# Local attention inside a token-routing block: the half-swapped queries and keys come from a transfer instead of a second projection, and ScalarE normalises one local step of four

### Which function is being tuned?

```python
def rotate_half(x):
    x1, x2 = jnp.split(x, 2, axis=-1)
    return jnp.concatenate([-x2, x1], axis=-1)

def local_mha(x, ln_g, ln_b, w_qkv, w_lo):      # x is (2, 512, 128), INNER is 1024
    ...
    qkv = xn @ w_qkv.T
    q, k, v = jnp.split(qkv, 3, axis=-1)
    ...
    q = q * cos + rotate_half(q) * sin
    k = k * cos + rotate_half(k) * sin
    ...
    sim = jnp.einsum('bhnqd,bhnkd->bhnqk', bq, bk) * DIM_HEAD ** (-0.5)
    sim = jnp.where(allow[None, None], sim, NEG)
    attn = jax.nn.softmax(sim, axis=-1)
    out = jnp.einsum('bhnqk,bhnkd->bhnqd', attn, bv)
    ...
    return out @ w_lo.T
```

### What does the change do?

A piece now covers a whole batch of 512 tokens, so a unit has four pieces instead of eight. TensorE projects each piece once. ScalarE copies it from PSUM to SBUF (`plain`), and four transfers issued by SyncE write it with its blocks of 32 partitions exchanged in pairs (`swapped`), one piece's exchange at a time. VectorE then multiplies both by sine and cosine in place, each 512 columns wide, and GpSimd adds them in two parts. Both buffers are rings of three. Of every four local steps ScalarE normalises the fourth, GpSimd the other three. The weights `qr` and `kr` are gone from the load; two of the weights' transfers share one semaphore.

```diff
-ROPE_PIECES = LOCAL_PIECES = 8
+ROPE_PIECES = LOCAL_PIECES = 4
+ROPE_RING = 3
-START_AT = [None, None, None, None, 0, 1, 2, 4]
-SECOND_AT = [5, 6, 7, 9, 10, 11, 13, 15]
-PIECES_AT = [1, 3, 5, 7, 9, 11, 13, 15]
+START_AT = [None, None, 0, 1]
+SECOND_AT = [3, 6, 9, 12]
+PIECES_AT = [0, 4, 8, 12]
-LOCAL_READ_LAG, ADD_LAG, ROUTED_READ_LAG = 2, 3, 1
+READ_LAG, SCALE_LAG, ADD_LAG = 1, 4, 5
...
         half_blocks[at].append((1, kind, *which))
-        half_blocks[at + lag].append((0, "read", *which))
-        if lag == LOCAL_READ_LAG:
-            half_blocks[at + ADD_LAG].append((0, "add", *which))
+        half_blocks[at + READ_LAG].append((0, "read", *which))
+        if local:
+            for part in range(2):
+                later = part if which[0] else 0
+                half_blocks[at + SCALE_LAG + later].append((0, "scale", *which, part))
+                half_blocks[at + ADD_LAG + 2 * later].append((0, "add", *which, part))
...
+def act_normalises(i):
+    return STEPS[i][0] < LOCAL_UNITS and i % 4 == 3
...
+        plain = [w_1f[:, 0:S], w_1f[:, 2 * S:3 * S], ropes[0]]
+        swapped = [w_1f[:, S:2 * S], w_1f[:, 3 * S:4 * S], ropes[1]]
...  SyncE
+            for k in range(ROPE_PIECES * LOCAL_UNITS):
+                sp.wait_ge(*read_out(PROJ_NO[k // ROPE_PIECES, k % ROPE_PIECES]))
+                if k >= 1:
+                    sp.wait_ge(f1["swapped"], 16 * 4 * k)
+                for r in range(4):
+                    sp.dma_start(swapped[k % ROPE_RING][r * 32:(r + 1) * 32, :],
+                                 plain[k % ROPE_RING][(r ^ 1) * 32:(r ^ 1) * 32 + 32, :]).then_inc(f1["swapped"], 16)
...  TensorE, proj
-                        q, r = ("q", "qr") if piece // 2 % 2 == 0 else ("k", "kr")
-                        t0 = piece // 4 * S + piece % 2 * QS
-                        tokens = y[:, t0:t0 + QS]
-                        mm(slot(n)[:, 0:QS], WF(q)[:, f], tokens)
-                        mm(slot(n)[:, QS:S], WF(r)[:, f], tokens).then_inc(f1["proj"], 1)
+                        mm(slot(n), WF("qk"[piece % 2])[:, f], half(y, piece // 2)).then_inc(f1["proj"], 1)
...  VectorE
-                    V.tensor_tensor(ropes[r % 2], slot(PROJ_NO[u, piece]),
-                                    C("rope")[:, piece % 2 * S:(piece % 2 + 1) * S], ALU.mult)\
-                        .then_inc(f1["projc"], 1)
+                def scale(u, piece, part):
+                    k = ROPE_PIECES * u + piece
+                    if part == 0:
+                        dve.wait_ge(f1["swapped"], 16 * 4 * (k + 1))
+                    t = (swapped, plain)[part][k % ROPE_RING]
+                    V.tensor_tensor(t, t, C("rope")[:, (1 - part) * S:(2 - part) * S], ALU.mult).then_inc(f1["scale"], 1)
...  ScalarE
+                def local(u, piece):
+                    k = ROPE_PIECES * u + piece
+                    act.wait_ge(f1["proj"], projected_no(u, piece))
+                    if k >= ROPE_RING:
+                        act.wait_ge(f1["rope"], 2 * (k - ROPE_RING + 1))
+                    A(plain[k % ROPE_RING], slot(PROJ_NO[u, piece]), ACT.Identity).then_inc(f1["projca"], 1)
...
+                def normalise(i):
+                    m = step_keys(*STEPS[i][::2])
+                    act.wait_ge(f1["rec"], i // 2 + 1)
+                    p = p_t[i % PROBS][:, 0:m]
+                    A(p, p, ACT.Identity, scale=prec[:, i % 8:i % 8 + 1]).then_inc(f1["nrma"], 1)
...  GpSimd
+                def rope(u, piece, part):
+                    k, b = ROPE_PIECES * u + piece, piece // 2
+                    x = [t[k % ROPE_RING][:, part * QS:(part + 1) * QS] for t in (plain, swapped)]
+                    if part == 0:
+                        pool.wait_ge(f1["scale"], 2 * (k + 1))
...
+                    if piece % 2 == 0:
+                        c0 = b * NW * 128 + part * 2 * QS
                         for h in range(2):
                             r = slice(h * W, (h + 1) * W)
+                            dst = qbd[u % 2][r, c0:c0 + 2 * QS].rearrange("p (w h q) -> p h w q", h=2, q=W)[:, h]
+                            last = P.tensor_tensor(dst, x[0][r].rearrange("p (w q) -> p w q", q=W),
+                                                   x[1][r].rearrange("p (w q) -> p w q", q=W), ALU.add)
+                            link(last)
+                        last = P.engine_nop()
                     else:
+                        c0 = b * S + part * QS
+                        last = P.tensor_tensor(kk[u % 2][:, c0:c0 + QS], x[0], x[1], ALU.add)
+                    last.then_inc(f1["rope"], 1)
```

More of the change, by code:

```diff
@@ L74 @@
 L1F_LOADS = 16 * 3
+L2_LOADS = 16 * 2
 L0_COLS = {"WQ": 128, "WK": 128, "WV": 128, "WO": 128, "gate": 8, "w1": 2048, "w3": 2048, "w2": 1024,
@@ L79 @@
 L1X_COLS = {"WQ": 128, "WK": 128, "WV": 128, "WO": 128}
[L80 removed]
+L1F_COLS = {"q": IN1, "k": IN1, "vo": 2 * IN1, "gqk": 2 * G * IN1, "gvo": 2 * G * IN1}
 L2_COLS = {"WQ": 128, "WK": 128, "WV": 128, "sw1": 256, "sw3": 256, "sw2": 256,
@@ L218, in l1f_schedule, with piece @@
     before = []
-    def piece(at, kind, which, lag):
+    def piece(at, kind, which, local=False):
         if at is None:
             before.extend([(kind, *which), ("read", *which)])
-            if lag == LOCAL_READ_LAG:
-                before.append(("add", *which))
+            before.extend((x, *which, part) for x in ("scale", "add") for part in range(2))
             return
         half_blocks[at].append((1, kind, *which))
-        half_blocks[at + lag].append((0, "read", *which))
-        if lag == LOCAL_READ_LAG:
-            half_blocks[at + ADD_LAG].append((0, "add", *which))
+        half_blocks[at + READ_LAG].append((0, "read", *which))
[4 more added lines that the diff above has]
+                half_blocks[at + ADD_LAG + 2 * later].append((0, "add", *which, part))
     for u in range(LOCAL_UNITS):
@@ L234, in l1f_schedule @@
         for p, at in enumerate([START_AT, SECOND_AT][u] if u < 2 else PIECES_AT):
-            piece(None if at is None else first + at, "proj", (u, p), LOCAL_READ_LAG)
+            piece(None if at is None else first + at, "proj", (u, p), True)
     last = UNIT_FIRST[LOCAL_UNITS - 1]
@@ L241, in l1f_schedule @@
             at = UNIT_FIRST[u - 1] + (FIRST_ROUTED_AT if u == LOCAL_UNITS else ROUTED_PIECES_AT)[p]
-            piece(at, "proj", (u, p), ROUTED_READ_LAG)
+            piece(at, "proj", (u, p))
     hot = 0
@@ L250, in l1f_schedule @@
                 hot += 1
-            piece(at, "gather", (group * len(GATHER_SETS) + k, "gather"), ROUTED_READ_LAG)
+            piece(at, "gather", (group * len(GATHER_SETS) + k, "gather"))
         for k in range(len(FLIP_SETS)):
             at = quads[2 + k] + FLIP_AT if group else last + FIRST_FLIPS_AT[k]
-            piece(at, "flip", (group * len(FLIP_SETS) + k, "flip"), ROUTED_READ_LAG)
-        piece(quads[1] + NULLS_AT if group else last + FIRST_NULLS_AT, "nulls", (group, "nulls"), ROUTED_READ_LAG)
+            piece(at, "flip", (group * len(FLIP_SETS) + k, "flip"))
+        piece(quads[1] + NULLS_AT if group else last + FIRST_NULLS_AT, "nulls", (group, "nulls"))
         ended = UNIT_END[LOCAL_UNITS + QUADS * (group + 1) - 1] - 1 + OUT_LAG
         if group < GROUPS - 1:
-            piece(ended + 2, "resflip", (group, "resflip"), ROUTED_READ_LAG)
+            piece(ended + 2, "resflip", (group, "resflip"))
             half_blocks[ended + BACK_LAG].append((1, "back", group))
     for c in range(B):
-        piece(UNIT_FIRST[UNITS - 1] + CIB_AT[c] + 4, "cib", (c, "cib"), ROUTED_READ_LAG)
+        piece(UNIT_FIRST[UNITS - 1] + CIB_AT[c] + 4, "cib", (c, "cib"))
     half_blocks[CLEAR_AT].append((1, "clear", 0))
@@ L309, with normalised @@
                 for x in SCHEDULE[:SCHEDULE.index(("out", LOCAL_UNITS))])
+def act_normalises(i):
+    return STEPS[i][0] < LOCAL_UNITS and i % 4 == 3
+def normalised(i):
+    by_act = sum(act_normalises(j) for j in range(i + 1))
+    return i + 1 - by_act, by_act
 def reader(u, piece):
@@ L314, in reader @@
         return {"gather": "scalar", "cib": "scalar", "flip": "vector", "nulls": "vector", "resflip": "vector"}[piece]
-    return "vector" if u < LOCAL_UNITS or piece == 1 else "scalar"
+    return "vector" if u >= LOCAL_UNITS and piece == 1 else "scalar"
 READ_OUT = [(reader(*x), sum(reader(*p) == reader(*x) for p in PIECES[:i + 1])) for i, x in enumerate(PIECES)]
@@ L344, in build @@
         w_1x = sb("w_1x", [128, L1X_N])
-        w_1f = sb("w_1f", [128, L1F_N])
+        w_1f = sb("w_1f", [128, BEFORE_W + L1F_N])
         w_2 = sb("w_2", [128, L2_N])
@@ L375, in WF @@
             a, n = L1F_AT[name]
-            return w_1f[:, a:a + n]
+            return w_1f[:, BEFORE_W + a:BEFORE_W + a + n]
         def W2(name):
@@ L454, in build @@
         assert 3 * NR * NQ + (PROBS - 4) * 130 <= T
-        assert 2 * S + len(FLIPS) * 128 <= L1F_AT["vo"][0]
+        assert 2 * S + len(FLIPS) * 128 <= BEFORE_W + L1F_AT["vo"][0]
         null_out = null_sel[:, 0:T]
```

(69 more changed lines are left out.)

6 lines of the change are left out of this document (1 added, 5 removed).

### What did one profiled run look like?

The page is one execution under the profiler, slowest core; times in us unless marked ns, Lnnn a source line. Parts: engine busy times, 40 slices in busy tenths (PEclk is TensorE's granted clock), DMA queues, the critical chain, the costliest instruction groups (busy, mean ns, idle before and its releaser), DMA issues.

```text
span 769.3 us, 13503 instructions
## 1 busy us (share of the span) xinstructions
PE 676.9 (88%) x4397; PEld 494.6 (64%) x4397; DVE 416.2 (54%) x1218; ACT 388.3 (50%) x1206; POOL 328.7 (43%) x519
## 2 busy tenths in 40 slices
PE   6998899988897789999999899999999899868872
PEld 3554344444465577778887689898888654457772
DVE  3663979857625577787887444544434252361112
ACT  3555344445544356776554465555556444524541
POOL 0000234310001288888888256767667200006761
PEclk9999999999999899999999999999999999979997
DMA  9910111100000000000000000000000000026873
GB/s 376 407 56 1 56 55 55 55 1 1 3 1 1 1 0 1 2 2 1 2 1 1 2 1 1 2 2 2 2 1 2 0 1 0 2 99 229 255 250 109
DMA packets 11173, 39.17 MB, mean 51 GB/s; under 512 B 2032, under 2 KB 4088, under 8 KB 10464
## 3 DMA queue, kind: packets, MB, share of 16 engines
q1 hardware_dynamic: 9632, 35.29, 12.5%
q0 software_dynamic: 1472, 3.02, 1.4%
HBM read 34.93 MB, written 3.38 MB: 50 GB/s over the span
## 4 chain that ended last, share of the span: by engine, by line
PE 65%; DVE 12%; POOL 7%; ACT 7%; issue 5%; DMA 3%; SPq 0%; DVEq 0%; POOLq 0%; ACTq 0%
PE ps L729 59%; PE ps L1058 3%; POOL arena L2409 2%; PE ps L841 2%; POOL arena L2424 2%; DMA arena<-token_rows,index 2%; DVE arena L1492 1%; DVE small L1491 1%; ACT ln L2061 1%; ACT ln L2062 1%; POOL ln L2424 1%; POOL arena L2413 1%; ACT arena L2092 1%; ACT arena L2179 1%; ACT arena L2101 1%
## 5 line engine op out<-in xcount | busy, mean ns | idle before, releaser
L729 PE MATMUL ps<-arena 128*128 128x128 f32 (+8 forms) x1028 | 125.0, 321 | 24.0 <-DVE arena L2012 7.9
L729 PEld LDWEIGHTS ps<-arena 128*128 128x128 f32 (+4 forms) x1028 | 98.6, 172 | 49.7 <-issue 12.5
L2424 POOL TENSOR_SCALAR arena<-arena,small 128x128 f32<-128x128 f32 (+1 forms) x160 | 92.3, 588 | 54.6 <-DVE small L1725 52.0
L729 PE MATMUL ps<-arena,w_1f 128*128 128x128 f32 (+3 forms) x416 | 93.4, 359 | 1.5 <-ACT arena L2224 1.0
L2385 POOL TENSOR_TENSOR arena<-arena 128x512 f32<-128x512 f32 x18 | 28.8, 1598 | 131.2 <-DVE arena L1574 131.2
L729 PEld LDWEIGHTS ps<-arena,w_1f 128*128 128x128 f32 (+1 forms) x416 | 65.0, 192 | 19.2 <-issue 14.6
L729 PE MATMUL ps<-y,shared_w 128*128 128x512 f32 x148 | 68.8, 608 | 1.9 <-DVE arena L1546 1.3
L729 PE MATMUL ps<-y,w_1f 128*128 128x256 f32 x256 | 67.0, 388 | 2.1 <-DVE ln L1691 2.1
L2458 POOL DMA_INDIRECT arena<-token_rows,index x23 | 22.4, 973 | 94.2 <-issue 92.4
L1691 DVE TENSOR_TENSOR ln<-ps,const 128x512 f32<-128x512 f32 x64 | 44.0, 687 | 30.9 <-PE ps L729 15.6
L2424 POOL TENSOR_SCALAR ln<-ln,small 128x128 f32<-128x128 f32 (+1 forms) x80 | 46.6, 594 | 22.6 <-DVE small L1725 21.0
(11 more groups left out here) (328 smaller groups left out, 1472.2 us busy)
## 6 DMA issues: line engine op xcount, KB each, us to landing
arena<-in_L SPq DMA_DIRECT2D x23, 514.0 KB, 4.9
w_1f<-in_L1f SPq DMA_DIRECT2D x1, 7168.0 KB, 29.6
arena<-expert_weights SPq DMA_DIRECT2D x8, 512.0 KB, 3.6
shared_w<-in_L SPq DMA_DIRECT2D x1, 2884.0 KB, 13.7
const<-in_const SPq DMA_DIRECT2D x1, 1437.0 KB
token_rows<-z SPq DMA_DIRECT2D x5, 256.0 KB, 2.6
null_sel<-in_null_sel SPq DMA_DIRECT2D x1, 1024.0 KB, 31.6
w_h<-in_hash SPq DMA_DIRECT2D x1, 1024.0 KB, 34.8
```

The source lines that it names most:

```text
L729: return nc.tensor.matmul(o, l, r, start=start, stop=stop, skip_group_check=True)
L2424: P.tensor_scalar(p[:, c0:c0 + m], p[:, c0:c0 + m], r, None, ALU.mult).then_inc(f1["nrm"], 1)
```

### How long did it take before?

| what | value |
|---|---|
| median of 3 runs | 773.6 us |
| the profiled execution's own time | 771.23 us |
| its span | 769.3 us |
| TensorE busy | 676.9 us (88%) |
| VectorE busy | 416.2 us (54%) |
| ScalarE busy | 388.3 us (50%) |
| GpSimd busy | 328.7 us (43%) |

### Faster or slower?

The kernel now needs 4.0% more time.

The changed kernel takes 803.71 us (median of 4 runs, 800.62 to 805.41) against 774.25 us before; the ratio is 1.0395, 95% interval 1.0362 to 1.0428. It is slower by about 30 us, where 757 us had been forecast.

What follows compares the result with a forecast made beforehand. VectorE was to become the limit at 16.7 us per unit, 17.3 us with waits instead of 20: 21 us saved over eight units, less 4 us for the opening, net -17 us from 774.25 us; predicted 757 us, range 746 to 769.

Steps and rivals of the forecast that it cites:

- one projection fewer on TensorE: Local attention: TensorE's projections fall from 67.0 us to 29.8 us, 37.2 us less, 4.7 us per unit.
- the opening: Ahead of the first local score, two exchanges run one after the other with nothing covering them: +4 us.
- the exchange: Local attention, steady running: each lands after some 2.6 us and fits between read and multiplication, three steps later.
- the relief: Local attention: of the 37 us TensorE gives up, 21 us are saved, 2.7 us in each of eight units.
- the unlikely case: Local attention: exchange over 4 us, VectorE stands before most multiplications, 21 us lost, about 790 us; slower by over 0.5%: 0.07.
- ScalarE's new work: Local attention: four normalisations and four evictions of 512 columns add 4 us per unit, 11.8 to 15.8 us.
- VectorE's cost per multiplication: Local attention: eight multiplications per unit stay at 0.687 us each if no cheaper, VectorE at 16.7 us per unit.
- 0.6 us of waits per unit: Local attention: waits of about 0.6 us beside VectorE's 16.7 us, so a unit takes 17.3 us instead of 20.
- its 2.7 us for all eight units: Local attention: each unit falls from 20 to 17.3 us, 2.7 x 8 = 21 us saved.

### Why was the prediction wrong?

The forecast was 757 us, from one projection fewer on TensorE (37 us), of which 21 us were to reach the end before VectorE became the limit, less 4 us for the opening (the first exchanges, which nothing covers). The kernel took 803.7 us against 774.3 us. **The main cause is the exchange of the halves by transfers: with it left out and everything else kept, the kernel takes 787.35 us, 1.014 of the kernel before instead of 1.0395, so it costs 16 us by the medians and 20 us by the ratios.** The rest comes from differences between further runs. The result lies 47 us above the forecast: about 16 us of the exchange (20 less the 4 that were foreseen), 9 us of ScalarE's copies with VectorE's operands in SBUF, 9 us of the coarse pieces, and 13.5 us because the relief was worth 7.5 us instead of 21.

1. *The exchange.* The forecast let it land in 2.6 us, the time of a 256 KB store, and so fit between the read and the multiplication three steps later. The store was one issue. The exchange is four transfers whose issues start 0.54 to 0.68 us apart, the last of which lands 1.98 us after its issue began, and all of it stands behind a copy of 0.64 us: 4.6 us. Three steps last 3.8 us (three sixteenths of a unit of 20.4 us). This is the step that failed first. The prediction did name the consequence, an exchange of over 4 us with VectorE standing before most multiplications and about 790 us, but as the unlikely case, at 0.07 for slower. It had counted one issue where the change has four per piece. VectorE's waits are in the trace, 28.8 us ahead of 21 of the 32 pieces, and with the multiplications and additions moved two steps later, transfers untouched, 12 us of the loss were gone (793.81 us, ratio 1.0241) and the waits down to 11.7 us.

2. *The opening.* Forecast with +4 us. The first masked maximum starts at 276.8 us, 11.5 us later than before, of which some 5 us lie ahead of the stage and are not the change's. With the exchange left out it starts at 271.8 us, 5.0 us earlier. The right sign, and about the size; these 5 us are part of the exchange's 16 to 20.

3. *ScalarE's new work.* The forecast added it up to 15.8 us per unit, below VectorE's 16.7 us, and so as free. Its normalisations are: given back to GpSimd they leave the kernel at 806.2 us, and in the kernel before they gain 5 us (ratio 0.9933). The 32 copies, with what they bring, are not. Each waits in ScalarE's order for the projection, and the evictions for which TensorE's next transposes wait come behind it. Taking the copies out as well and multiplying from PSUM brought 787.35 us to 775.75 us, 9 us by the ratios. A part of this may be GpSimd's: its normalisations took 770 ns beside multiplications with both operands in SBUF and 635 ns with one in PSUM. No run separates the copy's place in ScalarE's order from this. The forecast had held VectorE's cost per multiplication for the whole price of the new operands (0.687 us before, 0.728 us after, which was close).

4. *TensorE's relief.* The sum said 37.2 us of work less: 67.0 us of one group of products against 29.8 us for the 64 records of 512 columns left, at 0.465 us each. Those 64 records were mis-sized. With both products made from PSUM they are busy 35.5 us, 0.555 us each:

```profile
L749 PE MATMUL ps<-y,w_1f 128*128 128x512 f32 x64 | 35.5, 644 | 1.8 <-DVE ln L1713 1.8
```

The larger error is that the busy time of a group isn't the engine's: it overlaps with other groups. Three units of the kernel before, 343.69 to 404.86 us:

```profile
L729 PE MATMUL ps<-y,w_1f 128*128 128x256 f32 x96 | 24.7, 380 | 0.0
L729 PE MATMUL ps<-arena 128*128 128x128 f32 x84 | 13.6, 278 | 0.0
L729 PE MATMUL ps<-arena,w_1f 128*128 128x512 f32 x24 | 10.8, 592 | 0.0
L729 PE MATMUL ps<-arena,null_sel 128*128 128x128 f32 x48 | 9.9, 288 | 0.0
L729 PE MATMUL ps<-arena,ln 128*128 128x128 f32 x36 | 7.1, 279 | 0.0
...
343.69:404.86 61.17, 60.74 (x361) 50.23 (x361) 50.31 (x200) 36.25 (x154) 51.98 (x83) 1.00 0.01 1
```

These five groups alone add up to 66.1 us, in a stretch in which TensorE is busy 60.74 us. By the engine's own total, one projection of 512 columns instead of two of 256, with both products made from PSUM, saved 676.9 - 659.1 = 17.8 us, at nearly the same mean clock (0.965 and 0.957). This compares two arrangements and not the projection alone: within the coarse pieces, the second projection made again added 28.1 us (687.2), and in the fine pieces taking it out saved 12.9 us (664.0).

5. *The pace without a full engine.* The forecast took the largest sum of busy times and 0.6 us of waits per unit, 17.3 us. It was never reached. The longest pieces in the chain of waits (330 to 415 us) come once a unit; the numbers are start and duration. First before, then with one projection and both products from PSUM:

```profile
343.69 5.58 PE ps L729 x20
364.13 5.58 PE ps L729 x20
384.27 5.58 PE ps L729 x20
```

```profile
351.59 5.57 PE ps L749 x18
372.24 5.57 PE ps L749 x18
```

Before, a unit takes 20.4 us with TensorE full. With one projection and both products from PSUM, TensorE is busy 17.2 of 20 us and the unit still takes 20.65 us. In place of the full engine the trace shows a ring of waits. The chain of waits of this run has one turn of it, from the end of the value products to the next transposes:

```profile
378.04 0.46 PE ps L749 x4
...
378.52 0.02 ACT arena L2254
...
378.80 0.39 ACT arena L2234
...
379.32 0.41 PE ps L1078 x2
```

TensorE's products end at 378.50, ScalarE evicts them (L2254) and then the transposes (L2234) that free the bank, and only at 379.32 does TensorE go on: 0.82 us in which a faster TensorE helps nothing. From 295 to 415 us TensorE waited for these evictions 17.2 us (before: 1.7 us):

```profile
PE ps L1078 <- ACT arena L2234: 12.7, 24, 1.7
PE ps L1078 <- ACT arena L2237: 4.5, 7, 1.2
```

The ring is not the whole chain: from 387.62 to 392.49 us, 4.9 us of this unit, the chain runs through VectorE's masked maxima and multiplications, GpSimd's additions and a normalisation before TensorE goes on. No run shortened the ring, so its worth is read from the trace and not tested.

Where the work was split differently, other partners came in. With the second projection alone taken out of the kernel before (769.49 us), GpSimd is busy 17.6 to 17.8 of 20 us and holds 87% of the chain there (375 to 396 us). With ScalarE's normalisations added to that it is 766.75 us, and this is all that the idea is worth without the exchange: 7.5 us, where the normalisations alone gave 5 us and the projection alone 4 us. The forecast also took its 2.7 us for all eight units, though TensorE was busy only 16.71 of 20 us in an early one. Timed from every sixteenth masked maximum to the next, in one execution of each kernel, the first four units took 25.9, 23.2, 20.4 and 22.5 us before and 25.3, 23.3, 19.9 and 23.6 us in this run, which is no gain; the next three took 20.5, 20.0 and 20.2 us before and 19.5, 18.5 and 18.3 us in this run. Nearly all of the relief reached the end in the later units, where TensorE had been full. In the changed kernel's arrangement of four coarse pieces the same arithmetic takes 775.75 us, another 9 us of loss; which of its sides counts (512 columns at once on TensorE, VectorE's pairs of multiplications, or the lags) was not taken apart.

The account in ratios: exchange +0.0255, copies and SBUF operands +0.0115, coarse pieces +0.0122, one projection and shared normalisation -0.0097; the sum is +0.0395, as measured. It closes by its making, as each run is compared with the next; each of the four ratios carries an interval of 0.003 to 0.005 to either side, each difference thus about 0.005 to 0.006 (4 us).

*The clock* may have a share that stays open. The granted clock stands at 0.67 and 0.68 of full from 275 to 315 us, where before it was 1.00. It follows the waits here: TensorE stood from 264.4 to 275.5 us, and the granted clock was 0.50, its lower level of 1.2 GHz, from 270 to 280 us; with the exchange left out it was 0.80 and 0.89 in the two stretches from 275 to 315 us. TensorE kept busy ahead of the first step had the full clock there (1.00 from 265 to 275 us instead of 0.59), but again 0.73 and 0.67 in those two stretches, and its runs took between 797.63 and 809.93 us. What the lower clock costs within the exchange's 20 us is therefore not known. The Trainium skill, "TensorE: Matmul & The Clock Gate", Part 1, gives 1.2 GHz for an idle and 2.4 GHz for a busy TensorE, and the stretches at 0.50 and 1.00 agree.

### What carries over to other kernels?

Price a transfer inside a pipeline from the engine that makes its data to the moment at which its reader may go: copy, every issue one after the other, and landing, against the steps that stand between them in the order. When the fullest engine is relieved, don't take the next sum of busy times for the new pace: look for the ring of waits through two engines (here value product, two evictions, transpose) and for an engine that was already nearly full, and don't put a copy that waits for something into the order of an engine in that ring. Don't add the busy times of overlapping groups of products; compare the engine's own totals, and ask in which stretches that engine is full, as the relief counts there.

### What did the runs show of the hardware?

- A transfer of 64 KB inside SBUF cost the SyncE queue 0.59 us for its issue (median; 0.51 at least) and landed 2.0 us after its issue began; with four in a row the first three issues took 1.95 us, as long as the landing of the fourth. Over the local steps, kernel after:

```profile
L719 SPq DMA_DIRECT2D w_1f<-w_1f x75: 507/590/1648, 283.0 to 439.5; - x75
```

- GpSimd's normalisations took longer where VectorE multiplied two operands in SBUF. A normalisation pair in the changed kernel, and the multiplications beside it:

```profile
387.60 1.96 POOL L2473 TENSOR_SCALAR ln<-ln,small 128x64 f32<-128x64 f32 x2 [0.55 <-DVE small L1753]
```

```profile
387.88 1.29 DVE L1718 TENSOR_TENSOR ln<-ln,const 128x512 f32<-128x512 f32 x2
```

The pair took 1.96 us; such pairs, of a step with 64 keys and one with 128, took 1.01 to 1.19 us in the kernel before. Of the 14 such pairs in the changed kernel from 275 to 445 us four took 1.46 to 1.96 us and ten 1.01 to 1.02 us; with VectorE reading one operand from PSUM all 14 took 1.01 to 1.03 us. Over the stretch from 275 to 445 us the 128-column normalisation took 615 ns before, 635 ns with VectorE reading one operand from PSUM, and 770 ns with both in SBUF. The Trainium skill, "GPSIMD Engine Reference", 8. Key points, says that GpSimd shares its SBUF interfaces with VectorE and contends with VectorE's instructions that have two SBUF inputs; these rows agree.
